# Attention and a gated FFN on one core: scores of one head paired with the row maximum of another, an exponential per head, and the FFN's matmuls dealt to half positions

## The chip, the core and the metric

One core of a Trainium2 chip. The metric is the device time of one execution in microseconds (us); lower is better. Engines: TensorE (PE; its weight loads are shown as PEld), VectorE (DVE), ScalarE (ACT), GpSimd (POOL) and SyncE (SP), which issues the transfers.

## What is computed

x is 4 x 1024 x 256. Cut to what matters:

```
xn = layernorm(x)
qkv = xn @ w_attn + b_attn                     # 16 heads of 16
q, k = rope(q), rope(k)                        # the angle goes by the head's number
attn = softmax(causal(q @ k^T)) * 256 ** -0.5
s = (attn @ v) @ w_proj + b_proj
h = silu(xn @ Wg^T) * (xn @ Wu^T)              # 1024 inner rows, weights dequantised from integers
g = silu(h @ Wd^T)
out = x + s * g
```

## The kernel before

Work goes in 4 batches of 4 slots. A slot g (0 to 15, s within its batch) is 4 heads. After about 95 us of set-up, each slot has a head loop and a tail. All engines run their own hand-written order and meet at semaphores.

**The head loop** has 12 steps k. A step is one tile of 128 keys against a chunk c of up to 512 queries; the widths n are 512, 384, 256, 128 (c = 0), then 512 four times, then 512, 384, 256, 128 (c = 1). With 4 heads a step there are 48 positions i, or 24 pairs of heads p. In the queue of TensorE, for each pair p (`pe_batch`):

- **scores, ST** (L772): two matmuls of n columns, one for each head of the pair, in row halves 0 and 1 of the array (50 rows each), into banks 0 and 1. They first wait until the exponential of the pair before has read both banks;
- **maxima, MX** (L672): two matmuls of the next slot's scores the other way round (queries down, keys across), in halves 0 and 1 (48 rows). DVE takes each one's row maximum (L976 without a mask, L973 with it); from the maxima come the shifts that the next slot's exponentials need (cs, ct). MX uses the NMB = 3 banks 2, 3, 4 in turn. The widths of MX are 384, 512, 256, 128, then 512, ...: in the first two steps they are not those of ST;
- **FFN** (L720): a unit of 128 inner rows has a gate product G and an up product U of 6 terms, each cut in two row halves. Phase ph does half 0 of product ph beside half 1 of product ph-1; 9 phases of 6 terms make the 4 units of a slot. `FFN_AT` deals three terms to a pair. Ahead of an even phase TensorE waits until DVE has read G (`g_read`), ahead of an odd one until ACT has read U (`u_read`).

After the pairs of step k comes **PV** of step k-1 (L696): 4 heads in 4 column groups, 2 passes. ACT does one exponential for a pair (L556, 2n columns), and in the third, sixth, ... step a tanh of G (L567), the copy of U (L518), and a few others; DVE does `gated` (L1015) after the tanh, and the transposes of the PV bank (L994) and reciprocals; with s = 0 also the statistics of the next batch, with s = 2 two gate products. POOL masks the diagonal steps (L440) and does the products of a unit (`pool_hid`).

**The tail**: the q and k products P of slot g+3 (L645), the last PV, the transpose of the shifts, and the FFN's down product (L708), before which the last unit's hid must be there.

Of the kernel before, what the change touches and what calls it, by code (L numbers as in the profile page):

```python
# [32 lines left out]
KEEP_STEPS = (3, 4, 6, 7)  # L33
# [53 lines left out]
assert MXH == NPOS and MXH % NMB == 0  # L87
# [31 lines left out]
def build(nc, x, w_attn, b_attn, w_proj, b_proj, gate_w, gate_scale, up_w, up_scale, down_w, down_scale,  # L119
# [3 lines left out]
    with ctx:  # L123
# [74 lines left out]
        st = ctx.enter_context(nc.psum_tensor("st", [P, 2, CH], F32))  # L198
        bank = [st[:, i, :] for i in range(2)] + [ctx.enter_context(nc.psum_tensor(f"bank{i}", [P, CH], F32)) for i in range(2, 8)]
# [81 lines left out]
        EXP0, PV0, O0, PAIR0 = 1, PR, 1, NC  # L281
# [149 lines left out]
        def pool_batch(pool, b, last):  # L431
            for s in range(SLOTS):
                g = SLOTS * b + s
                for k in range(NSTEP):
                    if diagonal(k):

                        pool.wait_ge(exp_done, count(EXP0 + HP * (NSTEP * g + k + 1)))
# [108 lines left out]
        def act_batch(act, b, last):  # L546
            for s in range(SLOTS):
                g = SLOTS * b + s
                for k in range(NSTEP):
                    _, n = step_tokens(k)  # L550
                    for pair in range(HP):
                        p = HP * k + pair
                        act.wait_ge(st_done, count(NPOS * g + 2 * p + 2))
                        if pair == 0:
                            act.wait_ge(pv_done, count(NSTEP * g + k + 1))
                        nc.scalar.activation(prob[:, k % PR, 2 * pair:2 * pair + 2, 0:n], st[:, :, 0:n], ACT.Exp).then_inc(exp_done, 1)  # L556
                        if k % 3 == 2 and pair == 0:

                            n_u = UNITS * g + k // 3
                            act.wait_ge(g_done, count(n_u + 1))  # L560
                            act.wait_ge(g_read, count(n_u + FREE))
                            if s == 0 and k == 2:
                                act.wait_ge(zg_done, count(4 * b + FREE))
                            if s == 2 and k in (5, 8):
                                act.wait_ge(gate_done, count(4 * b + k // 3 + FREE))
# [641 lines left out]
```

## Time and profile before

| | us |
|---|---|
| median of 3 runs | 1061.87 (1057.92 to 1064.39) |
| the profiled execution, its own time | 1068.21 |
| its span, from the first instruction to the last | 1066.4 |
| granted clock of TensorE over the span | 0.918 of full speed |
| head loops of the 16 slots together | 745 |

Each row of the profile is one group, one wait or one merged stretch of instructions; L772 is line 772 of the kernel. Busy time of matmuls is modelled at their ends, so spacings between starts say more than durations.

### The profile page before, as it was taken

To read this page: it belongs to the slowest core of one execution; us is meant where nothing else is said; L and a number is where in the kernel's file an instruction comes from. 1 tells how busy PE (TensorE), PEld (TensorE's weight loads), DVE (VectorE), ACT (ScalarE), POOL (GpSimd) and SP (SyncE) were. 2 spreads that over 40 slices of the span, in tenths; PEclk is the share of its full clock that TensorE was granted. 3 is DMA by queue.
4 is the path that set the end of the run, shared out by engine and by line. 5 is a ranking of instruction groups with operands and counts; after the bars stand their busy time and mean duration, and the time that the engine had idled before them with its cause. 6 is when DMAs were issued, how large, how long until landed. Compare 5 with 4: busy or idle time off the path is not lost.

```text
span 1066.4 us, 20019 instructions
## 1 busy us (share of the span) xinstructions
PE 885.6 (83%) x6024; PEld 530.5 (50%) x6024; DVE 685.6 (64%) x1830; ACT 441.0 (41%) x623; POOL 349.7 (33%) x388
## 2 busy tenths in 40 slices
PE   0865897989898888889888888888989898888886
PEld 0733363645457454544547445454638454444535
DVE  7875777576666676667576676657566756566114
ACT  0402535354441545445351454535352554445350
POOL 6300327224242235424232244513233342424232
PEclk9965999989999898999999899999999999998787
DMA  7332121120202212130202302030211202020001
GB/s 192 114 123 81 31 72 31 55 72 21 82 17 88 81 29 72 30 112 16 86 16 64 105 17 86 16 118 23 71 31 32 95 17 85 17 70 2 1 1 40
DMA packets 41647, 61.56 MB, mean 58 GB/s; under 512 B 10177, under 2 KB 26433, under 8 KB 39490
## 3 DMA queue, kind: packets, MB, share of 16 engines
q1 hardware_dynamic: 41538, 60.20, 18.1%
q8 instruction: 56, 0.92, 0.4%
q14 instruction: 53, 0.43, 0.1%
HBM read 38.68 MB, written 20.97 MB: 56 GB/s over the span
## 4 chain that ended last, share of the span: by engine, by line
PE 61%; DVE 13%; issue 11%; ACT 10%; DMA 1%; SPq 1%; DVEq 1%; POOL 1%; ACTq 0%; POOLq 0%
PE bank L720 16%; PE bank L696 14%; PE st L772 10%; PE bank L708 8%; ACT prob L556 7%; PE bank L672 5%; PE bank L645 4%; DVE gated L1015 3%; ACT th L567 2%; PE bank L837 2%; DVE bank L973 2%; DVE mx L976 2%; DVE mx L973 1%; SPq L305 1%; DMA qk_parts<-qks 1%
## 5 line engine op out<-in xcount | busy, mean ns | idle before, releaser
L556 ACT ACTIVATE prob<-st 128x1024 f32<-128x1024 f32 (+3 forms) x384 | 311.4, 811 | 442.8 <-PE st L772 439.3
L772 PE MATMUL st<-qs,ks 50*128 50x512 f32 (+3 forms) x768 | 177.6, 442 | 63.1 <-ACT prob L556 52.9
L440 POOL TENSOR_SCALAR_AFFINE_SELECT prob<-prob 128x512 f32<-128x512 f32 x128 | 81.4, 636 | 451.4 <-ACT prob L556 451.3
L772 PEld LDWEIGHTS st<-qs,ks 50*128 50x128 f32 x768 | 76.7, 192 | 261.0 <-ACT prob L556 169.1
L976 DVE TENSOR_REDUCE mx<-bank 128x1 f32<-128x512 f32 x248 | 159.5, 680 | 46.9 <-PE bank L672 46.1
L696 PE MATMUL bank<-prob,vals 128*32 128x512 f32 (+3 forms) x1536 | 183.3, 553 | 0.0
L973 DVE CUSTOM_DVE_ANT_0 bank<-bank,causal 128x384 f32<-128x384 f32 (+3 forms) x248 | 118.9, 512 | 82.5 <-PE bank L672 75.3
L973 DVE CUSTOM_DVE_ANT_0 bank<-bank,causal,mx 128x512 f32<-128x512 f32 (+3 forms) x248 | 129.9, 555 | 64.3 <-PE bank L672 58.4
L672 PE MATMUL bank<-ks,qs 48*128 48x384 f32 (+2 forms) x744 | 145.9, 384 | 19.1 <-DVE mx L973 10.5
L720 PE MATMUL bank<-xnF,wg 64*128 64x512 f32 x384 | 128.0, 444 | 18.0 <-DVE gated L1015 18.0
L720 PE MATMUL bank<-xnT,wg 64*128 64x512 f32 x384 | 127.9, 443 | 17.3 <-DVE gated L1015 17.3
L720 PE MATMUL bank<-xnF,wu 64*128 64x512 f32 x384 | 127.9, 443 | 0.4 <-ACT prod L518 0.2
L720 PE MATMUL bank<-xnT,wu 64*128 64x512 f32 x384 | 125.9, 437 | 2.4 <-ACT prod L518 2.4
L708 PE MATMUL bank<-wd,hid 128*128 128x256 f32 x768 | 100.6, 292 | 8.5 <-POOL hid L407 5.0
L708 PEld LDWEIGHTS bank<-wd,hid 128*128 128x128 f32 x768 | 97.8, 199 | 10.0 <-issue 5.6
L396 POOL TENSOR_TENSOR prod<-gated,prod 128x512 f32<-128x512 f32 x48 | 61.6, 1284 | 121.9 <-ACT prod L518 121.4
L672 PEld LDWEIGHTS bank<-ks,qs 48*128 48x128 f32 x744 | 76.2, 199 | 34.3 <-DVE mx L973 17.9
L720 PEld LDWEIGHTS bank<-xnT,wg 64*128 64x128 f32 x384 | 73.7, 206 | 29.5 <-DVE gated L1015 25.6
L720 PEld LDWEIGHTS bank<-xnF,wg 64*128 64x128 f32 x384 | 73.2, 206 | 29.1 <-DVE gated L1015 25.7
L720 PEld LDWEIGHTS bank<-xnT,wu 64*128 64x128 f32 x384 | 71.4, 202 | 12.7 <-ACT prod L518 7.6
L720 PEld LDWEIGHTS bank<-xnF,wu 64*128 64x128 f32 x384 | 72.4, 205 | 9.8 <-ACT prod L518 3.9
L1015 DVE SCALAR_TENSOR_TENSOR gated<-th,bank 128x512 f32<-128x512 f32 x64 | 44.0, 687 | 45.9 <-ACT th L567 44.8
(117 smaller groups left out, 951.8 us busy)
## 6 DMA issues: line engine op xcount, KB each, us to landing
qk_parts<-qks SPq DMA_DIRECT2D x16, 1024.0 KB, 4.9
qs<-qk_parts SPq DMA_DIRECT2D x192, 64.0 KB, 2.3
ks<-qk_parts SPq DMA_DIRECT2D x192, 64.0 KB, 2.3
xin<-in_L_attn_x SPq DMA_DIRECT2D x8, 1024.0 KB, 5.8
out_y<-xin SPq DMA_DIRECT2D x16, 256.0 KB, 2.4
prob<-in_L_ffn_gate_w SPq DMA_DIRECT2D x1, 1024.0 KB, 7.1
prob<-in_L_ffn_up_w SPq DMA_DIRECT2D x1, 1024.0 KB, 9.5
gacc<-in_L_ffn_down_w SPq DMA_DIRECT2D x1, 1024.0 KB, 4.8
```

What stands on the lines that cost most here:

```text
L396: nc.gpsimd.tensor_tensor(prod[:, :], gated[:, :], prod[:, :], ALU.mult).then_inc(h_done, 1)
L440: nc.gpsimd.affine_select(out=own, in_=own, compare_op=ALU.is_ge, fill=0.0, base=0, pattern=[[0, GH], [1, P]], channel_multiplier=-1).then ...
L556: nc.scalar.activation(prob[:, k % PR, 2 * pair:2 * pair + 2, 0:n], st[:, :, 0:n], ACT.Exp).then_inc(exp_done, 1)
L645: mm = nc.tensor.matmul(bank[p_bank][:, :], wqk[:, w_part, k, s, :], xnT[:, x_part, k, c * CH:(c + 1) * CH], start=(k == 0 and n == 0), st ...
L672: nc.tensor.matmul(mx_bank(2 * tile + r, first)[:, 0:n], qs[par][at:at + KROWS, pair, i * P:(i + 1) * P], ks[par][at:at + KROWS, pair, c * ...
L696: mm = nc.tensor.matmul(bank[BANK_PV][32 * h:32 * h + 32, at:at + n], vals_all[:, v_at:v_at + BLK], prob[:, k % PR, h, 0:n], start=(j == 0 ...
L708: mm = nc.tensor.matmul(bank[BANK_G + m][:, i * E:(i + 1) * E], hid[:, h_part, unit, tokens], wd[:, w_part, UNITS * (s % 2) + unit, :], st ...
L720: return nc.tensor.matmul(dst[:, :], w[own, w_part, kt, t * P:(t + 1) * P], rows, start=(r == 0 and f == 0), stop=(r == 1 and f == FTERMS ...
L772: nc.tensor.matmul(bank[BANK_ST + r][:, 0:n], ks[par][at:at + KDIM, pair, j * P:(j + 1) * P], qs[par][at:at + KDIM, pair, first:first + n] ...
L973: nc.vector.tensor_tensor_reduce(src, src, causal[:, CH - n:CH], 1.0, dst if c else LOWEST, ALU.add, ALU.max, dst).then_inc(mx_read, 1)
L976: nc.vector.tensor_reduce(dst, src, AX.X, ALU.max).then_inc(mx_read, 1)
L1015: nc.vector.scalar_tensor_tensor(out=gated[:, :], in0=th[:, :], scalar=1.0, in1=bank[BANK_G][:, :], op0=ALU.add, op1=ALU.mult).then_inc(g_ ...
```

## The change

- ST and MX of the same position i are issued next to each other: ST of head h = i % 4 in row half h % 2, MX in the other half. Each position has its own waits: for the exponential three positions back, and for the maximum two positions back, both ahead of the ST.
- MX tiles are reordered (3, 2, 1, 0 for 2, 3, 1, 0), so that ST and MX have the same width at every position; within a tile half 1 goes first.
- ST gets three banks (0, 1, 2), MX two (3, 4) for three.
- One exponential for each head (n columns) for one of each pair (2n columns): 48 a slot for 24.
- The FFN's 54 term pairs go to positions, two and one in turn, for three to a pair of heads. Tanh, gated, copy of U, gates and the last unit's hid have their places in lists by position; the last unit's hid starts at positions 45 and 46, not after the loop; POOL's part of it stands ahead of the mask of step 11.
- At i = 0 the waits for the z of the batch before and for the split of the next q and k stand ahead of the first ST, not behind it.

The diff, cut to its core (lines that begin with @@ say where):

```diff
-MX_TILES = [(c, i, pair) for c, tiles in ((0, (2, 3, 1, 0, 4, 5, 6, 7)), (1, (7, 6, 5, 4))) for i in tiles for pair in range(HP)]
+MX_TILES = [(c, i, pair) for c, tiles in ((0, (3, 2, 1, 0, 4, 5, 6, 7)), (1, (7, 6, 5, 4))) for i in tiles for pair in range(HP)]
...
-PHASE_AT = (0, 2, 5, 8, 11, 14, 17, 20, 22)
-FFN_AT = [[(ph, f) for ph in range(PHASES) for f in range(FTERMS) if PHASE_AT[ph] + f // 3 == p] for p in range(NPOS // 2)]
+PHASE_AT = (0, 4, 10, 15, 21, 26, 32, 37, 41)
+FFN_AT = [[(ph, f) for ph in range(PHASES) for f in range(FTERMS) if PHASE_AT[ph] + 2 * f // 3 == i] for i in range(NPOS)]
+TANH_AT = (7, 18, 29, 40)
+GATE_TANH_AT, GATE_AT = (14, 25), (16, 28)
+GATED_AT = (8, 19, 30, 41)
+UP_AT = (13, 24, 35)
+HID_AT = (45, 46)
...
-BANK_ST, BANK_MX, BANK_PV, BANK_G, BANK_U = 0, 2, 5, 6, 7
-NMB = 3
+BANK_ST, BANK_MX, BANK_PV, BANK_G, BANK_U = 0, 3, 5, 6, 7
+NST, NMB = 3, 2
-P_BANKS = (BANK_MX + (MXH - 3) % NMB, BANK_MX + (MXH - 2) % NMB)
+P_BANKS = (BANK_ST + (NPOS - 3) % NST, BANK_MX + (MXH - 2) % NMB)
...
-        EXP0, PV0, O0, PAIR0 = 1, PR, 1, NC
+        EXP0, PV0, O0, PAIR0 = NST, PR, 1, NC
...
@@ pool_batch: in step k
-                    if k % 3 == 0 and k:
-                        pool_hid(pool, g, k // 3 - 1)
+                    if k in (3, 6, 8):
+                        pool_hid(pool, g, (3, 6, 8).index(k))
+                    if k == NSTEP - 2:
+                        pool_hid(pool, g, UNITS - 1)
-                pool_hid(pool, g, UNITS - 1)
@@ act_batch
-                    for pair in range(HP):
-                        p = HP * k + pair
-                        act.wait_ge(st_done, count(NPOS * g + 2 * p + 2))
-                        nc.scalar.activation(prob[:, k % PR, 2 * pair:2 * pair + 2, 0:n], st[:, :, 0:n], ACT.Exp).then_inc(exp_done, 1)
+                    for h in range(GH):
+                        i = GH * k + h
+                        act.wait_ge(st_done, count(NPOS * g + i + 1))
+                        nc.scalar.activation(prob[:, k % PR, h, 0:n], bank[BANK_ST + i % NST][:, 0:n], ACT.Exp).then_inc(exp_done, 1)
+                        if i == HID_AT[1]:
+                            act_hid(act, g)
-                act_hid(act, g)
@@ pe_mx: one matmul a call, in the other row half
-        def pe_mx(pe, g, tile, par, first=False):
+        def pe_mx(pe, g, m, par, first=False):
+            (c, i, pair), r = MX_TILES[m // 2], 1 - m % 2
@@ pe_batch
-                        pe.wait_ge(exp_done, count(EXP0 + HP * NSTEP * g + p))
-                        for r in range(2):
-                            at = r * ROWG
-                            nc.tensor.matmul(bank[BANK_ST + r][:, 0:n], ...).then_inc(st_done, 1)
-                            if p == 0 and not (last and s >= 2):
-                                pe.wait_ge(split_done, count(NC * (g + 3)))
-                            pe_mx(pe, g + 1, p, 1 - par)
-                        for ph, f in FFN_AT[p]:
+                    for h in range(GH):
+                        i = GH * k + h
+                        pair, r = h // 2, h % 2
+                        pe.wait_ge(exp_done, count(NPOS * g + i + 1))
+                        if with_mx:
+                            if i == 0:
+                                if s == 0:
+                                    pe.wait_ge(z_done, count(4 * b + FREE))
+                                if not (last and s >= 2):
+                                    pe.wait_ge(split_done, count(NC * (g + 3)))
+                            pe.wait_ge(mx_read, count(MXH * (g + 1) + i + 1 - NMB))
+                        at = r * ROWG
+                        nc.tensor.matmul(bank[BANK_ST + i % NST][:, 0:n], ...).then_inc(st_done, 1)
+                        if with_mx:
+                            pe_mx(pe, g + 1, i, 1 - par)
+                        for ph, f in FFN_AT[i]:
@@ dve_batch
-                        if k % 3 == 2 and h == 1:
-                            dve_half(dve, g, k // 3)
+                        if i in GATED_AT:
+                            dve_half(dve, g, GATED_AT.index(i))
+                        if i == HID_AT[0]:
+                            dve_hid(dve, g, s, UNITS - 1)
-                dve_hid(dve, g, s, UNITS - 1)
```

## Rows read from the trace of the kernel before

**Rows 1.** The page: TensorE busy, and the chain that ended last, by engine.

```profile
PE 885.6 (83%) x6024; PEld 530.5 (50%) x6024; DVE 685.6 (64%) x1830; ACT 441.0 (41%) x623; POOL 349.7 (33%) x388
...
PE 61%; DVE 13%; issue 11%; ACT 10%; DMA 1%; SPq 1%; DVEq 1%; POOL 1%; ACTq 0%; POOLq 0%
```

**Rows 2.** Waits of TensorE: who, for whom, us in total, times, longest.

```profile
PE st L772 <- ACT prob L556: 52.9, 94, 1.1
PE bank L720 <- DVE gated L1015: 35.3, 48, 0.9
...
PE bank L672 <- DVE mx L973: 10.5, 14, 2.9
```

**Rows 3.** Timeline, slot 7, steps 4 and 5: start, us, engine, idle before.

```profile
529.84 0.50 PE L772 MATMUL st<-qs,ks 50*128 50x512 f32 x2 [0.21 <-ACT prob L556]
...
530.18 0.40 PE L672 MATMUL bank<-ks,qs 48*128 48x512 f32 x2
...
530.41 1.03 ACT L556 ACTIVATE prob<-st 128x1024 f32<-128x1024 f32 x1 [0.62 <-PE st L772]
530.41 0.40 PE L720 MATMUL bank<-xnF,wu 64*128 64x512 f32 x1
...
530.61 1.29 DVE L976 TENSOR_REDUCE mx<-bank 128x1 f32<-128x512 f32 x2 [0.45 <-PE bank L672]
530.65 0.39 PE L720 MATMUL bank<-xnF,wu 64*128 64x512 f32 x1
...
531.57 0.50 PE L772 MATMUL st<-qs,ks 50*128 50x512 f32 x2
...
533.13 0.68 ACT L567 ACTIVATE th<-bank,gsh 128x512 f32<-128x512 f32 x1
...
533.29 0.50 PE L772 MATMUL st<-qs,ks 50*128 50x512 f32 x2 [0.98 <-ACT prob L556]
...
533.95 0.69 DVE L1015 SCALAR_TENSOR_TENSOR gated<-th,bank 128x512 f32<-128x512 f32 x1 [0.33 <-ACT th L567]
...
534.69 0.49 PE L720 MATMUL bank<-xnF,wg 64*128 64x512 f32 x1 [0.67 <-DVE gated L1015]
...
535.66 1.07 PE L696 MATMUL bank<-prob,vals 128*32 128x512 f32 x8
...
536.66 0.50 PE L772 MATMUL st<-qs,ks 50*128 50x512 f32 x2
```

**Rows 4.** Timeline of TensorE, slot 7: where steps 0, 4, 8, 9 begin and end.

```profile
513.19 0.50 PE L772 MATMUL st<-qs,ks 50*128 50x512 f32 x2
...
528.11 0.50 PE L772 MATMUL st<-qs,ks 50*128 50x512 f32 x2
...
544.14 0.50 PE L772 MATMUL st<-qs,ks 50*128 50x512 f32 x2
...
547.27 0.79 PE L720 MATMUL bank<-xnF,wg 64*128 64x512 f32 x1 [0.66 <-DVE gated L1015]
...
550.66 0.45 PE L772 MATMUL st<-qs,ks 50*128 50x384 f32 x2
...
559.04 0.64 PE L696 MATMUL bank<-prob,vals 128*32 128x256 f32 x8
```

**Rows 5.** Groups by line and shape: count, busy us, mean ns, idle before.

```profile
L556 ACT ACTIVATE prob<-st 128x512 f32<-128x512 f32 x64 | 38.2, 597 | 41.7 <-PE st L772 41.3
...
L976 DVE TENSOR_REDUCE mx<-bank 128x1 f32<-128x512 f32 x248 | 159.5, 680 | 46.9 <-PE bank L672 46.1
```

**Rows 6.** Busy time in the head loops of all 16 slots; slots 4, 6, 7.

```profile
336.56:387.96 51.40, 41.10 (x273) 22.22 (x273) 36.70 (x110) 25.18 (x35) 17.66 (x20) 0.90 0.23 73
...
455.95:503.38 47.43, 40.13 (x274) 20.39 (x273) 34.22 (x89) 24.95 (x34) 15.86 (x19) 0.93 0.19 64
513.19:559.04 45.85, 39.54 (x273) 19.99 (x272) 31.80 (x87) 23.33 (x31) 15.38 (x19) 0.93 0.18 55
...
sum 744.99, PE 635.45 PEld 322.33 DVE 503.34 ACT 386.60 POOL 281.84; mean PE 39.72 PEld 20.15 DVE 31.46 ACT 24.16 POOL 17.61
```

More of the change, by code:

```diff
@@ L567, in act_batch @@
+                            t = UNITS * (s % 2) + unit
                             nc.scalar.activation(th[:, :], bank[BANK_G][:, :], ACT.Tanh, scale=gsh[:, t:t + 1]).then_inc(th_done, 1)
-                        if pair == 1 and s == 0 and k in KEEP_STEPS:
-                            act_keep(act, b, KEEP_STEPS.index(k))
-                        if pair == 1 and k % 3 == 0 and k:
-                            act_up(act, g, s, k // 3 - 1)
-                        if pair == 0 and s == 2 and k in (3, 6):
-                            act.wait_ge(g_read, count(UNITS * g + k // 3 + FREE))
-                            act_tanh(act, b, 0, k // 3 - 1, th[:, :])
+                        if s == 0 and i in KEEP_AT:
+                            act_keep(act, b, KEEP_AT.index(i))
@@ L576, in act_batch @@
+                        if i in UP_AT:
+                            act_up(act, g, s, UP_AT.index(i))
+                        if s == 2 and i in GATE_TANH_AT:
+                            m = GATE_TANH_AT.index(i)
+                            act.wait_ge(g_read, count(UNITS * g + m + 1 + FREE))
+                            act_tanh(act, b, 0, m, th[:, :])
+                        if i == HID_AT[1]:
+                            act_hid(act, g)
                 more = not (last and s >= SLOTS - 3)
@@ L660, in mx_bank @@
             return bank[m % 4] if first else bank[BANK_MX + m % NMB]
-        def pe_mx(pe, g, tile, par, first=False):
-            c, i, pair = MX_TILES[tile]
+        def pe_mx(pe, g, m, par, first=False):
+            (c, i, pair), r = MX_TILES[m // 2], 1 - m % 2
             n = min((i + 1) * P - c * CH, CH)
-            if not first:
-                pe.wait_ge(mx_read, count(MXH * g + 2 * tile + 2 - NMB))
-            elif tile >= 2:
-                pe.wait_ge(mx_read, 2 * tile - 2)
-            for r in range(2):
-                at = r * ROWG
-                nc.tensor.matmul(mx_bank(2 * tile + r, first)[:, 0:n], qs[par][at:at + KROWS, pair, i * P:(i + 1) * P],
-                                 ks[par][at:at + KROWS, pair, c * CH:c * CH + n], start=True, stop=True).then_inc(mx_done, 1)
+            if first and m >= 4:
+                pe.wait_ge(mx_read, m - 3)
+            at = r * ROWG
+            nc.tensor.matmul(mx_bank(m, first)[:, 0:n], qs[par][at:at + KROWS, pair, i * P:(i + 1) * P],
+                             ks[par][at:at + KROWS, pair, c * CH:c * CH + n], start=True, stop=True).then_inc(mx_done, 1)
         def pe_ct(pe, g):
@@ L887, in _ @@
             pe.wait_ge(k0_in[0], 16 * LOADS)
-            for m in range(4 * HP):
+            for m in range(4 * GH):
                 pe_mx(pe, 0, m, 0, True)
             pe.wait_ge(qk1_in[0], 16 * 2 * LOADS)
-            for m in range(4 * HP, NMX):
+            for m in range(4 * GH, MXH):
                 pe_mx(pe, 0, m, 0, True)
@@ L970, in dve_mx @@
                 if c:
-                    dve.wait_ge(mx_read, count(MXH * g + 2 * MX_TILES.index((0, i, pair)) + r + 1))
+                    dve.wait_ge(mx_read, count(MXH * g + 2 * MX_TILES.index((0, i, pair)) + 2 - r))
                 dve.sem_inc(held_dve, 1)
```

50 lines of the change are left out of this document (22 added, 28 removed).

## Prediction

> **What bounds the kernel now.** I read four views, in this order. The chain that ended last says which engine to look at: TensorE carries 61% of it, DVE 13%, ACT 10%, and "issue" 11% [rows 1]. So the span is TensorE's order of work plus what it waits for. The page's busy share of 83% is no measure of how full it is, since matmuls overlap at their ends.
>
> The waits of TensorE name the stalls: 52.9 us in 94 waits for the exponential that must empty the ST banks, 35.3 us in 48 waits for DVE's read of G, three a slot, and only 10.5 us for masked maxima, set-up included [rows 2].
>
> The timeline shows both stalls. ST of a pair starts at 529.84, its exponential at 530.41 and takes 1.03: 0.57 + 1.03 + 0.06 makes a loop of 1.65 us a pair whatever TensorE has to do [rows 3]. What it has to do is less: ST to MX 0.34, MX to FFN 0.23, and a pair of half-row FFN matmuls every 0.235 (530.41, 530.65), so 1.27 us with three terms. At 531.57 comes the other stall: a pair without FFN terms waits 0.98 for the exponential, and then TensorE stands until 534.69 for tanh (533.13) and gated (533.95). A PV of 512 columns holds TensorE 1.0 us (535.66 to 536.66) [rows 3].
>
> The head loops are where all this happens: 745 us of the span, 46.6 a slot [rows 6]. In slot 7 steps 0 to 3 take 14.9, steps 4 to 7 16.0, step 8 6.5, steps 9 to 11 8.4 [rows 4].
>
> Third term, the clock. Slot 7's loop ran at a granted clock of 0.93 and slot 4's at 0.90 [rows 6]: stretches at 1.2 in place of 2.4 GHz. One begins in step 8, behind 3.1 us (544.14 to 547.27) in which TensorE had two ST and two MX pairs and a wait: its next FFN matmul takes 0.79 where that after the same wait in step 5 takes 0.49 [rows 3, 4]. Step 8 is made like step 5, but takes 6.52 against 5.09 (531.57 to 536.66) [rows 3, 4]. So a dip costs some 1.4 us.
>
> **The change, part by part.**
>
> *TensorE's own work does not shrink.* ST and MX ran two halves beside each other before and do so after; with widths matched the columns are the same. A wide position costs 0.235 for the pair (0.34 when it starts behind a wait or a PV), and 1.125 FFN terms on average, 0.26. A PV and the changes around it cost 1.0 + 0.1. Wide steps so need 4 x 0.5 + 1.2 = 3.2 us of TensorE. A loop comes to some 34 us: narrow pairs I take at 0.15 to 0.19 (weight loads), FFN 54 x 0.235 = 12.7, eleven PVs 10, ST and MX 9.5, waits' restarts 1 to 2.
>
> *ST's three banks* take the exponential out of TensorE's way. An exponential of 512 columns takes 0.60 [rows 5]; position i waits for that of i-3, issued three positions (over 1.5 us) before. The 52.9 us go, to nearly nothing. The price is on ACT: 2 x 0.60 - 1.03 = 0.17 for each pair, 384 x 0.17 = 65 us more busy, 4.1 a slot. ACT had 24.2 busy in 46.6 [rows 6], so it has 28 in 41 and hides it; it does come ahead of the tanh, which then waits for one exponential of 0.60 and not for one of 1.03.
>
> *MX's two banks* put DVE in the way instead. A maximum starts 0.43 behind its matmul (530.18 to 530.61) and takes 0.645 (two in 1.29) [rows 3]. TensorE may be one maximum ahead of the one DVE works on. Before, a pair could be issued with one maximum outstanding, three after it; now it is one, and two. Whatever else stands in DVE's queue, gated 0.69, a transpose 0.71 with its reciprocal 0.25 [rows 3], now stops TensorE two positions later: behind the wait stand ST, all FFN terms and PV, and behind ST the exponentials.
>
> *The FFN's places.* Product G ends at positions 7, 18, 29, 40; the next even phase begins at 10, 21, 32. Between them lie three ST/MX pairs and a PV: 3 x 0.235 + 1.0 = 1.7, against the chain tanh 0.68, gated 0.69, up to 0.6 for the exponential in hand and as much for the maximum ahead of gated, 2.0 to 2.6. Before, one pair and no PV lay between. So the wait of 0.7 falls to 0.3 to 0.9 and what is left is shared with the maxima's wait. U's copy (positions 13, 24, 35, phase at 15, 26, 37) has the one exponential and 0.68 ahead of it and about 0.6 of cover: 0.4 to 0.7 of wait appears three times a slot, bounded below by nothing.
>
> *The walk.* I wrote down the three queues position by position with these prices. Steps 4 and 5 as the example, from 0 at position 16: 17 at 0.5, 18 at 1.2 (maximum 16 released), 19 at 1.8, PV 3 (128 wide), 20 at 2.6; 21 at 3.1 (waits for maximum 19), G's wait ends at 3.8; 22 at 4.4; 23 at 5.1, behind the transpose; PV 4, and step 6 begins at 7.0. The steps come to 3.6, 3.3, 3.3, 3.3, 2.6, 4.4, 3.9, 3.3, 3.6, 3.3, 3.3 and 1.6 up to the last PV of the loop, 39.5 together. Set against slot 7 [rows 4]: steps 0 to 3 13.5 for 14.9; 4 to 7 14.2 for 16.0; 8 3.6 for 6.5; the rest 8.2 for 8.4. Steps 4 to 7 are ruled by DVE: 16 x 0.645, two gated and a transpose with reciprocal make 12.6, TensorE's own is 11.6.
>
> *What the walk leaves out.* ST starts 0.1 later behind a PV where nothing else hides it, 0.8 a slot. Twice as many waits in TensorE's queue: between nothing (met already) and the 0.11 by which a restart is dearer, 48 x 0.11 = 5 a slot; nearer to nothing, since a spacing of 0.235 shows weights loaded ahead, and I take 0.8. So 41.1 a slot, 658 in 16. To that come:
> - the first slot of a batch, 51.4 against 45.85 in slot 7 [rows 6], for reasons that stay (DVE ends the batch before; ST 0 now waits too): about 13 over four;
> - statistics with s = 0, DVE busy 36.7 for 31.8 [rows 6], half of it exposed now: 5;
> - gates with s = 2, 34.2 for 31.8 [rows 6], now in the way, and ST 0 behind the split: 10;
> - the last slot has no MX and is free of DVE: -4;
> - dips that stay outside batch starts, 8 at 1.4: 11. The longest stretch with little work falls from 3.1 to about 1.5 us, so most should go.
>
> Together 693 for 745: 52 us less. Tails stay (same instructions); the earlier hid of the last unit is hidden behind P, and in the three slots without P the mask of step 11 now stands behind POOL's part of it, so I count nothing. Set-up: same. The profiled execution goes from 1068 to 1016, the median of 1062 to 1010.
>
> **The rivals.**
>
> *The clock falls more often.* TensorE now meets two waits at each position and stands 0.2 to 0.9 us at many. For it: dips come behind little work and a wait, in all but few slots [rows 4, 6]. Against it: no stretch of the walk is as thin as the 3.1 us that brought one. At 1.4 us each the gain of 52 is gone with 37 dips more than the 8; with five a slot, 80, it is 72 x 1.4 = 101 dearer than forecast: 1111 for the median.
>
> The Trainium skill speaks for this rival (TensorE: Matmul & The Clock Gate, section "A second HAM failure mode: psum-queue depth-cycling"): a kernel that cycled its matmuls through PSUM banks idled briefly so often that the clock kept falling and rising. No row of the kernel before shows a dip from short waits alone.
>
> *DVE becomes the bound.* With half of DVE's other work exposed more than in the walk, or its releases 0.1 us later at each position (48 x 0.1 = 4.8 a slot), the loops take 46 a slot and the gain is gone: 1062, give or take 10. For it: DVE has 31.5 of busy time a slot [rows 6], the walk leaves it 9 us in 41. Against it: it has idle 46.9 us before the unmasked maxima alone [rows 5], and PVs give it time to catch up.
>
> *ST and MX do not run beside each other.* They have 50 and 48 rows, other weights, other banks. Then 48 more matmuls of 0.1 to 0.235, 9.5 us a slot, of which the stalls hide half: 46 a slot or more, 1062 to 1085. Against it: the gate and up matmuls of different products already go in pairs 0.00 apart, every 0.235 [rows 3].
>
> *More than forecast.* No dips left and the walk's waits half hidden (TensorE's 34 is the floor): 37 to 38 a slot, 955 to 985.
>
> **How the numbers follow.** Forecast (a gain between 2 and 8%) 0.60, more than forecast 0.13, DVE the bound 0.12, clock 0.08, side by side fails 0.07. The likeliest gives 1010. The range: the walk's own error, 2 us a slot, gives 978 to 1042; down to 970 takes in half of the larger gains, up to 1066 the DVE case and the upper end of the waits' price. About 0.06 lie below and 0.13 above. Within 1% (1051 to 1072, which is what repeated runs of this kernel can tell) 0.14, slower 0.12, faster 0.74.
>
> **What the next profile would show.** ST's wait for the exponential under 5 us; waits of TensorE for maxima (L973, L976) up from 10 to 60 or 80; the wait for gated 15 to 30, for U's copy some 15 to 25; 768 exponentials, 376 us; ST and MX starting within 0.1 of each other; loops of 41 to 45 a slot, at a clock of 0.94 or more. I am wrong if the loops' clock is at or below 0.92, if a wide step without a DVE extra takes more than 3.5 us, or if ST and MX start 0.2 apart.

## The result and the profile after

The changed kernel takes 1030.68 us (median of 4 executions, 1028.71 to 1034.87), the kernel before on the same chips 1063.13 (1057.92 to 1065.64): a ratio of 0.971 (0.966 to 0.976), 32 us less. The forecast was 1010, its range 970 to 1066. The profiled executions stand 39.0 apart (1068.21 to 1029.18): that of before lay 5.1 over its median and that of after 1.5 under its own, so 6.6 us of the miss lie in the execution that was taken as the base. One execution of a later kernel (e3) took 1517 us where its other three took 996 to 998, and is left out of its ratio.

The page of the changed kernel, the rows that answer to [rows 1]; the last one is the exponential's line (busy us, mean ns of one | idle before, and its releaser):

```profile
PE 878.4 (86%) x6024; PEld 531.9 (52%) x6024; DVE 705.4 (69%) x1830; ACT 487.4 (47%) x1007; POOL 347.5 (34%) x388
...
PE 67%; DVE 14%; issue 11%; ACT 2%; DMA 2%; SPq 1%; DVEq 1%; POOL 1%; POOLq 0%; ACTq 0%
...
L561 ACT ACTIVATE prob<-bank 128x512 f32<-128x512 f32 (+3 forms) x768 | 361.1, 491 | 360.3 <-PE bank L784 351.4
```

ACT has 50 us more of exponentials (361.1 for 311.4; forecast 65) and all but left the chain, 10% to 2%. DVE stayed in it. The waits of TensorE in the changed kernel (us, times, longest), against [rows 2]:

```profile
PE bank L784 <- DVE mx L981: 47.7, 97, 2.9
...
PE bank L784 <- DVE mx L984: 17.5, 37, 1.4
PE bank L701 <- POOL prob L444: 10.7, 6, 2.4
PE bank L784 <- DVE qks L956: 5.2, 3, 1.7
...
PE bank L784 <- DVE th L1094: 4.6, 3, 1.6
PE bank L725 <- ACT prod L523: 4.1, 14, 0.8
PE bank L725 <- DVE gated L1023: 4.0, 20, 0.8
...
PE bank L784 <- ACT prob L561: 0.6, 3, 0.2
```

The wait for the exponential fell from 52.9 to 0.6 and that for gated from 35.3 to 4.0. In their place stand 134 waits of ST and MX for a maximum (L981 with the mask, L984 without), 65.2 us.

The head loops of the changed kernel, slots 4 to 7 and 15, and the sum of all sixteen (length, busy of PE, PEld, DVE, ACT, POOL, granted clock, share of the DMAs, GB/s), against [rows 6]:

```profile
329.10:377.28 48.18, 40.85 (x273) 21.68 (x273) 36.05 (x109) 28.05 (x58) 15.97 (x19) 0.93 0.23 75
388.65:430.60 41.95, 37.65 (x274) 18.67 (x273) 32.50 (x87) 25.87 (x54) 24.62 (x26) 1.00 0.19 62
445.30:491.87 46.57, 41.44 (x273) 22.68 (x273) 33.99 (x88) 27.45 (x56) 15.28 (x18) 0.89 0.17 60
501.70:543.66 41.96, 37.69 (x273) 18.59 (x273) 32.54 (x87) 25.87 (x54) 15.03 (x18) 1.00 0.19 59
...
967.77:1001.25 33.48, 30.73 (x225) 16.69 (x224) 6.22 (x11) 24.06 (x54) 15.04 (x18) 1.00 0.00 1
sum 694.49, PE 616.95 PEld 316.50 DVE 508.76 ACT 426.82 POOL 272.31; mean PE 38.56 PEld 19.78 DVE 31.80 ACT 26.68 POOL 17.02
```

Slots 1, 3, 5, 7, 9 and 11 take 41.9 to 42.0 at a clock of 1.00 (2.4 GHz throughout); slot 13 takes 42.9 at 0.96. In the kernel before slot 7 had 45.85 at 0.93. The last slot, which has no MX matmuls and no maxima to wait for, takes 33.48.

Steps 4 and 5 of slot 7 in the changed kernel (start, us, idle before), against [rows 3]:

```profile
516.17 0.49 PE L784 MATMUL bank<-qs,ks 50*128 50x512 f32 x1
516.17 0.49 PE L677 MATMUL bank<-ks,qs 48*128 48x512 f32 x1
...
516.73 2.61 DVE L984 TENSOR_REDUCE mx<-bank 128x1 f32<-128x512 f32 x4 [1.51 <-PE bank L677]
...
517.82 0.40 PE L725 MATMUL bank<-xnF,wg 64*128 64x512 f32 x1
...
518.50 0.68 ACT L573 ACTIVATE th<-bank,gsh 128x512 f32<-128x512 f32 x1
518.51 0.43 PE L701 MATMUL bank<-prob,vals 128*32 128x128 f32 x8
...
519.32 0.69 DVE L1023 SCALAR_TENSOR_TENSOR gated<-th,bank 128x512 f32<-128x512 f32 x1
...
520.06 0.50 PE L725 MATMUL bank<-xnF,wg 64*128 64x512 f32 x1 [0.17 <-DVE gated L1023]
...
523.16 0.50 PE L784 MATMUL bank<-qs,ks 50*128 50x512 f32 x1
```

ST and MX start together (within 0.1 us of each other at 660 of the 720 positions that have both). DVE reads four maxima in a row in 2.61, 0.65 each. The two steps take 6.99; the walk had 7.0.

The matmuls behind gated wait 0.17 where they waited 0.67. The last term of G starts at 517.82 and tanh at 518.50, beside a PV. In the kernel before, the last term of G and the PV behind it were these:

```profile
530.88 0.39 PE L720 MATMUL bank<-xnF,wg 64*128 64x512 f32 x1
531.21 0.42 PE L696 MATMUL bank<-prob,vals 128*32 128x128 f32 x8
```

and tanh came at 533.13 [rows 3], 2.25 behind that term in place of 0.68, because it stood behind the exponential of the next pair. Over the first three units of all slots the median of this distance is 2.35 before and 0.69 after, and that from the last term of G to the next product's first term in the same bank is 3.9 before and 3.0 after.

Of the 39.3 us by which the span is shorter, the loops give 50.5 (745.0 to 694.5) and start and end 1.5. The 15 stretches from the end of a loop to the next slot's first ST, the tails, take 12.8 back (199.9 to 212.7). Where: the end of the tail of slot 5, changed kernel.

```profile
442.01 1.57 PE L653 MATMUL bank<-xnT,wqk 128*128 128x512 f32 x6
445.30 0.49 PE L784 MATMUL bank<-qs,ks 50*128 50x512 f32 x1 [1.72 <-DVE qks L956]
```

In the kernel before, ST of that slot starts at 455.95, as the last matmuls of P end, and only MX waits. Now it stands 1.72 behind them.

### The profile page after: what moved, and what is told of

It is laid out like the page before. It is cut to its first block, busy times and chain, and to the rows that moved or that the text cites. A ratio compares the mean times of both kernels' runs of the same rounds, so it can differ in the third digit from the quotient of the medians.

```text
span 1027.1 us, 21405 instructions
## 1 busy us (share of the span) xinstructions
PE 878.4 (86%) x6024; PEld 531.9 (52%) x6024; DVE 705.4 (69%) x1830; ACT 487.4 (47%) x1007; POOL 347.5 (34%) x388
## 4 chain that ended last, share of the span: by engine, by line
PE 67%; DVE 14%; issue 11%; ACT 2%; DMA 2%; SPq 1%; DVEq 1%; POOL 1%; POOLq 0%; ACTq 0%
PE bank L725 18%; PE bank L784 14%; PE bank L701 13%; PE bank L713 9%; PE bank L677 6%; PE bank L653 4%; DVE mx L984 3%; PE bank L845 2%; DVE mx L981 2%; DVE bank L981 2%; DVE gated L1023 2%; SPq L309 1%; ACT prod L523 1%; DMA qk_parts<-qks 1%; DVE gacc L1016 1%
## 5 line engine op out<-in xcount | busy, mean ns | idle before, releaser
L561 ACT ACTIVATE prob<-bank 128x512 f32<-128x512 f32 (+3 forms) x768 | 361.1, 491 | 360.3 <-PE bank L784 351.4
L784 PE MATMUL bank<-qs,ks 50*128 50x512 f32 (+3 forms) x768 | 306.0, 413 | 83.2 <-DVE mx L981 47.7
L677 PE MATMUL bank<-ks,qs 48*128 48x512 f32 (+3 forms) x768 | 316.5, 432 | 4.7 <-DVE mx L981 4.7
L784 PEld LDWEIGHTS bank<-qs,ks 50*128 50x128 f32 x768 | 142.5, 190 | 297.4 <-DVE mx L981 126.7
L984 DVE TENSOR_REDUCE mx<-bank 128x1 f32<-128x512 f32 x256 | 167.0, 681 | 51.0 <-PE bank L677 49.3
L701 PE MATMUL bank<-prob,vals 128*32 128x512 f32 (+3 forms) x1536 | 165.8, 504 | 10.7 <-POOL prob L444 10.7
L981 DVE CUSTOM_DVE_ANT_0 bank<-bank,causal 128x512 f32<-128x512 f32 (+3 forms) x256 | 125.2, 504 | 66.7 <-PE bank L677 57.8
L981 DVE CUSTOM_DVE_ANT_0 bank<-bank,causal,mx 128x512 f32<-128x512 f32 (+3 forms) x256 | 135.1, 556 | 44.7 <-PE bank L677 38.4
L677 PEld LDWEIGHTS bank<-ks,qs 48*128 48x128 f32 x768 | 146.6, 196 | 21.3 <-DVE mx L981 9.8
L725 PE MATMUL bank<-xnT,wg 64*128 64x512 f32 x384 | 141.0, 424 | 1.9 <-DVE gated L1023 1.5
L725 PE MATMUL bank<-xnT,wu 64*128 64x512 f32 x384 | 138.9, 418 | 1.5 <-ACT prod L523 1.3
L725 PEld LDWEIGHTS bank<-xnF,wg 64*128 64x128 f32 x384 | 72.2, 199 | 10.6 <-DVE gated L1023 7.1
L981 DVE DVE_READ_ACCUMULATOR2_ANT mx<- 128x1 f32 x512 | 72.6, 142 | 0.0
```

The lines of the kernel that those rows point to most:

```text
L561: nc.scalar.activation(prob[:, k % PR, h, 0:n], bank[BANK_ST + i % NST][:, 0:n], ACT.Exp).then_inc(exp_done, 1)
L677: nc.tensor.matmul(mx_bank(m, first)[:, 0:n], qs[par][at:at + KROWS, pair, i * P:(i + 1) * P], ks[par][at:at + KROWS, pair, c * CH:c * CH ...
L701: mm = nc.tensor.matmul(bank[BANK_PV][32 * h:32 * h + 32, at:at + n], vals_all[:, v_at:v_at + BLK], prob[:, k % PR, h, 0:n], start=(j == 0 ...
L725: return nc.tensor.matmul(dst[:, :], w[own, w_part, kt, t * P:(t + 1) * P], rows, start=(r == 0 and f == 0), stop=(r == 1 and f == FTERMS ...
L784: nc.tensor.matmul(bank[BANK_ST + i % NST][:, 0:n], ks[par][at:at + KDIM, pair, j * P:(j + 1) * P], qs[par][at:at + KDIM, pair, first:firs ...
L981: nc.vector.tensor_tensor_reduce(src, src, causal[:, CH - n:CH], 1.0, dst if c else LOWEST, ALU.add, ALU.max, dst).then_inc(mx_read, 1)
```

## The experiments

Twelve kernels. Ratios are against the kernel before on the same chip, where its median was between 1056.6 and 1063.1 us. So a difference of a few us between two kernels that ran on different chips is read as an effect only where their profiles show where it lies.

| run | what it is | median us | ratio (95%) |
|---|---|---|---|
| e1_mask_first | after, one thing moved on POOL | 1030.70 | 0.976 (0.972 to 0.980) |
| e2_short_max | after, maxima over 128 columns | 969.92 | 0.918 (0.911 to 0.924) |
| e3_banks_2_3 | after, ST 2 banks, MX 3 | 998.18 | 0.943 (0.939 to 0.948) |
| e4_ffn_by_pairs | after, FFN and the rest at the old places | 1144.77 | 1.082 (1.078 to 1.087) |
| e5_places_alone | before + the new places | 1019.73 | 0.962 (0.959 to 0.965) |
| e6_exp_alone | before + one exponential a head | 1057.67 | 0.998 (0.995 to 1.000) |
| e7_less_on_dve | e3 + less in DVE's way + ST 0 ahead | 965.99 | 0.912 (0.909 to 0.914) |
| e8_pairs_3_mx_banks | e4 with banks 2 and 3 | 1105.51 | 1.043 (1.039 to 1.047) |
| e9_pairs_less_on_dve | e5 + less in DVE's way | 1017.01 | 0.960 (0.955 to 0.965) |
| e10_3_2_less_on_dve | e7 with banks 3 and 2 | 1008.92 | 0.952 (0.948 to 0.957) |
| e11_filler | before + 18 more matmuls a slot | 1044.56 | 0.985 (0.980 to 0.990) |
| e12_st0_first | e3 + ST 0 ahead of the slot's waits | 990.01 | 0.934 (0.928 to 0.940) |

### The changed kernel, one part undone or moved

**e1_mask_first.** POOL's part of the last hid goes back behind the mask of step 11:

```diff
-                    if k == NSTEP - 2:
-                        pool_hid(pool, g, UNITS - 1)
...
+                pool_hid(pool, g, UNITS - 1)
```

> The changed kernel with POOL's part of the last unit's hid (step 11) put back behind the mask of step 11; nothing else differs. Theory A (the tails of the slots, 12.8 us longer than before the change, grew because the last PV waits for a mask that stands behind POOL's products): TensorE's six waits of PV for the mask, 10.7 us, fall under 1 us, the down product waits some 5 us for hid again in the three slots without P, and the time is 4 to 8 us under the changed kernel's 1031, so 1023 to 1027. Rival B (the tails are set by the exponential and hid chain of ACT and DVE, POOL's order hides in it): no more than 1 us, 1030.

Nothing moved: 1030.70 for 1030.68. The wait of the last PV for the mask did fall, 10.7 to this row:

```profile
PE bank L700 <- POOL prob L444: 4.8, 6, 1.4
```

and the tails with s = 1 fell from 14.7 to 13.8, some 3 us together. The loops took 699 for 694.5 in the profiled execution, most of it in slots 10, 12 and 14 at a lower granted clock (0.92 for 1.00 in slot 12), which is no answer to the mask. So the times do not show the 3 us. A wait of six times is not worth its own sum.

**e2_short_max.** DVE reads the last 128 columns of each maxima bank in place of up to 512, so the row maxima are those of 128 keys only; everything else stays.

```diff
-            src = mx_bank(m, first)[:, 0:n]
+            src = mx_bank(m, first)[:, n - P:n]
+            n = P
```

> The changed kernel, but DVE takes each maximum over 128 columns and not over all n (the output is not the reference's); TensorE's work is unchanged. Theory A (in the changed loop TensorE stands behind DVE's release of the two MX banks): an unmasked maximum falls from 0.65 to about 0.3 us, the waits of TensorE for maxima (70 us) to a few, a loop of slots 1 and 3 from 42.0 to 35 to 36 us, the time to 930 to 960. Rival B (the loop is at TensorE's own rate, or at ACT's with 48 exponentials): loops stay above 40, the time above 1010.

969.92, 61 us less, between what the two theories expected. The loop of slot 7 in this kernel, and its largest wait of TensorE for a bank of maxima:

```profile
463.80:503.10 39.30, 35.88 (x275) 19.22 (x275) 21.36 (x87) 25.46 (x54) 15.08 (x18) 1.00 0.19 63
```
```profile
PE bank L784 <- DVE mx L982: 30.3, 63, 2.3
```

With DVE at 21.4 in place of 32.5 busy, the loops of s = 1 and 3 give 2.6 (41.9 to 39.3; expected were 35 to 36), and those with s = 2, which have extra DVE work, give 5 to 7. All loops together come to 643.1, 51 less; another 10.6 lie ahead of the first slot, in the set-up (94.1 to 83.5), which reads maxima too. So DVE's work costs time, but not one for one. The unmasked maxima make 2.4 us of waits now, the masked ones still 30.3: two banks are few even for short reads.

**e3_banks_2_3.** The split of banks turned round; P takes two of MX's banks, as in the kernel before.

```diff
-BANK_ST, BANK_MX, BANK_PV, BANK_G, BANK_U = 0, 3, 5, 6, 7
-NST, NMB = 3, 2
-P_BANKS = (BANK_ST + (NPOS - 3) % NST, BANK_MX + (MXH - 2) % NMB)
+BANK_ST, BANK_MX, BANK_PV, BANK_G, BANK_U = 0, 2, 5, 6, 7
+NST, NMB = 2, 3
+P_BANKS = (BANK_MX + (MXH - 3) % NMB, BANK_MX + (MXH - 2) % NMB)
```

> The changed kernel with the banks dealt the other way: two for ST, three for MX as before the change. Theory A (DVE is what TensorE waits for, an exponential of 0.6 us is short enough for two ST banks): waits for maxima fall by half or more, waits for exponentials come back with under 20 us, loops 40 to 41 us for 42.0, the time 1005 to 1025. Rival B (the three ST banks are what brought the gain): the waits for exponentials come back with 40 us or more, the time 1045 to 1065.

998.18: 32.5 us better than the change, more than expected. Its waits of TensorE:

```profile
PE bank L784 <- ACT prob L561: 18.4, 50, 0.6
...
PE bank L784 <- DVE mx L984: 7.5, 16, 1.0
...
PE bank L784 <- DVE mx L981: 5.7, 10, 1.8
```

The exponential costs 18.4 with two banks in place of 0.6 with three; the maxima cost 13.2 with three in place of 65.2 with two. Loops take 663.3. The last slot, without maxima, is 2.4 longer than with three ST banks (35.84 for 33.48): ST's third bank has a worth, and it is small.

**e4_ffn_by_pairs.** The pairing, the exponential per head and banks 3 and 2 stay; FFN terms go back to three at even positions, and tanh, gated, U's copy and the gates to their old places.

```diff
-PHASE_AT = (0, 4, 10, 15, 21, 26, 32, 37, 41)
+PHASE_AT = (0, 4, 10, 16, 22, 28, 34, 40, 44)
-TANH_AT = (7, 18, 29, 40)
-GATED_AT = (8, 19, 30, 41)
-UP_AT = (13, 24, 35)
+TANH_AT = (9, 21, 33, 45)
+GATED_AT = (9, 21, 33, 45)
+UP_AT = (15, 27, 39)
```

> The changed kernel with the FFN's terms, tanh, gated, copy of U and the last hid in their old places by pairs of heads (three terms at each even position of a phase, phases 12 positions apart for two); pairing, exponentials and banks as in the changed kernel. Theory A (the places of the FFN removed the waits for gated and the stretches in which the clock fell): the waits for gated come back with 20 to 35 us, the clock of the loops falls from 0.96 to 0.93, the time is 1045 to 1065. Rival B (the gain is the exponentials' wait alone, the places are worth under 5 us): 1025 to 1036.

1144.77, 8% slower than before and 114 us over the change, far beyond what either theory expected. The waits of TensorE, and the loops of two slots of this kernel:

```profile
PE bank L723 <- DVE gated L1021: 58.6, 48, 2.2
...
PE bank L782 <- DVE mx L979: 56.6, 91, 2.9
```
```profile
282.60:335.87 53.27, 45.15 (x277) 24.97 (x277) 32.56 (x86) 25.92 (x54) 15.10 (x18) 0.81 0.14 47
553.80:599.47 45.67, 37.63 (x277) 20.17 (x277) 32.55 (x86) 26.05 (x54) 15.11 (x18) 1.00 0.16 54
```

These are slots 3 and 7: the same instructions, the other engines equally busy, and nearly the same waits of TensorE (8.1 us in 11 and 8.0 in 12). One takes 53.27 at a clock of 0.81, the other 45.67 at 1.00, so the lower clock goes with 7.6 us in a slot. At the new places the same pairing is granted 0.948 over the span, at the old ones 0.892. What decides between the two clocks in slots that wait alike, no run shows.

**e8_pairs_3_mx_banks.** e4 with e3's edit of the banks.

> The slow kernel (FFN by pairs of heads, 1145) with two ST banks and three MX banks. Theory A (it is slow because TensorE meets the waits for maxima and for gated one after the other, and the clock falls in them): waits for maxima fall from 74 to under 20 us, the clock rises from 0.89 to 0.92, the time is 1060 to 1100. Rival B (the three terms at every other position are what costs, by leaving positions with a pair of matmuls between two waits): within 15 us of 1145.

1105.51, above what was expected, 39 under e4, at a clock of 0.900. The maxima's waits fall to about 15, the exponential's rise to 31.9 and gated's to 65.2. So banks 2 and 3 help here as well, but the old places stay a loss whatever the split.

### The kernel before with one part alone

**e5_places_alone.** The pairs of the kernel before, its banks, its one exponential a pair; only the places are new. Two small ones move with them that the diff below does not show: POOL's part of the third hid (step 8 for 9) and `KEEP_AT`.

```diff
+PHASE_AT = (0, 4, 10, 15, 21, 26, 32, 37, 41)
+FFN_AT = [[(ph, f) for ph in range(PHASES) for f in range(FTERMS) if (PHASE_AT[ph] + 2 * f // 3) // 2 == p] for p in range(NPOS // 2)]
+TANH_AT, UP_AT = (3, 9, 14, 20), (6, 12, 17)
+GATED_AT = (8, 19, 30, 41)
```

> The kernel before with only the places of the FFN, tanh, gated, copy of U and the gates moved to those of the change (pair p takes what the change gives to positions 2p and 2p+1); pairs of ST and MX, one exponential for a pair and the banks stay. Theory A (the places are half of the gain: three pairs and a PV between the end of G and its next use cover tanh and gated, and the clock no longer falls): the waits for gated fall from 35 to under 12 us, the clock of the span rises from 0.92 to 0.94 or more, the waits for the exponential stay at 50 to 80 us, the time is 1015 to 1040. Rival B (the places pay only together with the three banks, the exponential's loop of 1.65 us a pair takes the place of the waits removed): 1050 to 1062.

1019.73: faster than the whole change. The loop of one of its slots with s = 3, and its waits:

```profile
496.30:538.50 42.20, 36.63 (x273) 19.09 (x272) 31.69 (x86) 23.72 (x31) 15.06 (x18) 1.00 0.19 61
```
```profile
PE st L776 <- ACT prob L559: 56.2, 142, 0.9
PE bank L724 <- ACT prod L521: 11.2, 16, 0.7
PE bank L724 <- DVE gated L1019: 10.9, 19, 0.8
```

The exponential's wait is as long as before, gated's is down from 35.3 to 10.9, and 8.6 of that is given back to U's copy. The waits are some 13 us less and the loops 46 less. The rest is in TensorE's own busy time: 602 us in the 16 loops for 635 [rows 6], in slot 7 36.6 for 39.5, at a clock of 1.00 for 0.93. Tanh starts 0.78 us (median) behind the last term of G, nearly as in the change; in e4, at the old places, 3.16.

**e6_exp_alone.** Two exponentials of n columns for one of 2n, each waiting for its own ST; two ST banks.

```diff
-                        nc.scalar.activation(prob[:, k % PR, 2 * pair:2 * pair + 2, 0:n], st[:, :, 0:n], ACT.Exp).then_inc(exp_done, 1)
+                        for r in range(2):
+                            nc.scalar.activation(prob[:, k % PR, 2 * pair + r, 0:n], st[:, r, 0:n], ACT.Exp).then_inc(exp_done, 1)
```

> The kernel before with one exponential a head in place of one a pair, nothing else: two ST banks, both exponentials waited for before the next pair. Theory A (the exponential is on TensorE's path before the change, and the fixed 0.17 us of a second instruction is paid there): a pair's loop grows from 1.65 to 1.75 to 1.82 us, 24 pairs in 16 slots make 30 to 55 us, the time 1085 to 1115, the wait for the exponential over 90 us. Rival B (ACT's start on the first head 0.1 us earlier pays for it): within 10 us of before, 1050 to 1070.

1057.67 (10 executions) for 1059.43: nothing, as rival B had it. Its timeline shows why:

```profile
524.92 0.50 PE L773 MATMUL st<-qs,ks 50*128 50x512 f32 x2 [0.22 <-ACT prob L557]
525.45 1.09 ACT L557 ACTIVATE prob<-st 128x512 f32<-128x512 f32 x2 [0.59 <-PE st L773]
...
526.65 0.50 PE L773 MATMUL st<-qs,ks 50*128 50x512 f32 x2
```

Both ST matmuls of a pair still start together, so the second exponential follows the first: the two take 1.09 for 1.03, begin 0.53 behind ST for 0.57, and the STs stand 1.73 apart, as in [rows 3]. That is neither the 0.17 more that theory A expected nor a gain. The wait for the exponential does rise, from 52.9 to 58.1; why the time doesn't show these 5 us is not known (the granted clock was 0.927 to 0.933 for 0.919 to 0.928 on the same chip). The split buys something only where ST is issued by the head.

**e9_pairs_less_on_dve.** e5 with the relief of DVE that e7 has (below), pairs and exponentials as before.

> The kernel before with the new places of the FFN (1020) and with DVE's other work moved as in the fastest version (transposes in the tail, gates at positions 3 and 13, statistics in the narrow steps), but ST and MX by pairs of heads, one exponential a pair, two ST and three MX banks. Theory A (beside the places, ST beside MX with an exponential a head is worth what it takes out of the exponential's loop, and DVE's places pay mostly there): 1000 to 1012, waits for the exponential still 50 us or more, loops of slots 1 and 3 at 40.5 to 41.4. Rival B (what made the fastest version was DVE's relief and the places, the pairing nothing): 965 to 985.

1017.01, over what was expected (slots 1 and 3 take 43.4, not 40.5 to 41.4) and at most 3 under e5, which is not clear of the noise. The wait for the exponential is still 53.7 in 138, and those for maxima are 21 us in all, as in e5. In the pair structure moving DVE's work changes no wait.

**e11_filler.** The kernel before, with the MX pair of p = 5, 11, 17 issued four times over: the same numbers into the same bank, no new wait.

```diff
+            for n_extra in range(extra):
+                for r in range(2):
+                    at = r * ROWG
+                    nc.tensor.matmul(mx_bank(2 * tile + r, first)[:, 0:n], qs[par][at:at + KROWS, pair, i * P:(i + 1) * P], ...)
...
-                            pe_mx(pe, g + 1, p, 1 - par)
+                            pe_mx(pe, g + 1, p, 1 - par, extra=3 if p in (5, 11, 17) else 0)
```

> The kernel before with matmuls for nothing: the MX pair of p = 5, 11 and 17 is done four times over (same operands, same bank, the last one counts), 0.7 us of work in the wait for gated, in the stretch in which the clock falls. Theory A (the clock falls for want of work there, and a dip costs 1.4 us): the granted clock rises from 0.92 to 0.94 or more, step 8 of slots 3, 7, 11 takes 5.1 and not 6.5, the time falls by 10 to 30 us, 1030 to 1050. Rival B (the clock falls for the wait itself, or the extra work only delays): clock 0.93 or less, 1058 to 1075.

1044.56, 16 us less than before with more work: a ratio of 0.985, small but clear of noise. Added are 18 matmuls a slot (none in the last slot), in three places, each in half of the rows and of 512 columns; those at p = 5 have 256. Step 8 of slot 7 in this kernel begins and ends with the first and last row:

```profile
539.82 0.50 PE L777 MATMUL st<-qs,ks 50*128 50x512 f32 x2
...
541.90 0.86 PE L673 MATMUL bank<-ks,qs 48*128 48x512 f32 x6
...
542.95 0.49 PE L725 MATMUL bank<-xnF,wg 64*128 64x512 f32 x1
543.92 1.07 PE L701 MATMUL bank<-prob,vals 128*32 128x512 f32 x8
544.91 0.45 PE L777 MATMUL st<-qs,ks 50*128 50x384 f32 x2
```

It takes 5.09 in place of 6.52 [rows 4]: the first FFN matmul behind the wait takes 0.49, not 0.79, and the extra matmuls lie where TensorE stood for gated anyway. The part of the step behind the wait, in the kernel before and in this one (granted clock third from the end):

```profile
547.27:550.66 3.39, 3.39 (x14) 1.19 (x14) 1.34 (x4) 0.20 (x1) 1.24 (x2) 0.53 0.00 0
```
```profile
542.95:544.91 1.96, 1.96 (x16) 0.76 (x14) 1.49 (x4) 0.20 (x1) 1.24 (x2) 1.00 0.00 0
```

The same work takes 3.39 at a clock of 0.53 and 1.96 at 1.00. Step 8 of slots 3 and 11 falls to 5.09 as well; in slot 8 it has become 6.49. The clock over the span is 0.937 to 0.943, for 0.919 to 0.930 on the same chip.

### Towards a better version

**e7_less_on_dve.** e3, and the following moved: the second turn of the shifts from position 1 into the tail; gates to positions 3 and 13; statistics to 10 to 17; ACT's part of the last hid behind the last exponential; the mask ahead of POOL's part; and ST 0 ahead of the waits for z and the split.

```diff
-GATE_TANH_AT, GATE_AT = (14, 25), (16, 28)
-HID_AT = (45, 46)
-STATS_AT = range(13, 13 + 3 * NJ, 3)
+GATE_TANH_AT, GATE_AT = (1, 10), (3, 13)
+HID_AT = (45, 47)
+STATS_AT = range(10, 10 + NJ)
...
-                        if s and (k, h) == (0, 1):
-                            dve_turn(dve, g - 1, s - 1, 1)
+                if s < SLOTS - 1:
+                    dve_turn(dve, g, s, 1)
```

> The bank split two for ST and three for MX (998), and DVE's other work taken out of the places where TensorE waits for its maxima: the transposes of the slot before in the tail, the two gate products at positions 3 and 13 for 16 and 28, the statistics in the narrow steps; the mask of step 11 ahead of POOL's hid and ScalarE's hid behind the last exponential; the first ST ahead of the waits for z and the split. Theory A (what is left over 33 to 35 us in a loop is DVE's queue): loops of s=2 from 44.7 to 40, others from 39.7 to 39, the waits of PV for the mask from 13 us to under 5, the time 970 to 985. Rival B (TensorE's own order sets 39.7, DVE's places are hidden by three banks): 993 to 1003.

965.99 (964.82 to 966.80), the fastest of all and better than expected, 64.7 under the change and 8.8% under before, at a clock of 0.967. The loops with s = 2 come to 41.6 (expected 40), those with s = 1 and 3 to 39.2. Its waits of TensorE:

```profile
PE bank L778 <- ACT prob L560: 21.5, 56, 0.6
...
PE bank L778 <- DVE mx L981: 5.2, 6, 2.3
```

**e10_3_2_less_on_dve.** e7 with banks 3 and 2. The first ST uses a bank of P's then, so it stays behind the slot's waits.

> The fastest version (966) with the bank split of the change, three for ST and two for MX, and so with the waits for z and the split ahead of the first ST (its bank is one of P's). Theory A (the second MX bank missing costs TensorE a wait at most positions of the wide steps, whatever DVE is relieved of): waits for maxima 40 us or more, the time 990 to 1005. Rival B (two MX banks hurt only through the gates, transposes and statistics): 966 to 978.

1008.92, dearer than expected: 43 us over e7, and still 22 under the change. Its waits:

```profile
PE bank L783 <- DVE mx L980: 42.4, 92, 3.0
...
PE bank L783 <- DVE mx L983: 7.8, 30, 0.4
```

Moving DVE's other work out of the way took only 15 of the 65 us off the maxima's waits; the third bank takes them to under 10 (e7). What makes them is in the main the number of banks.

**e12_st0_first.** e3 with only the first ST ahead of the waits for z and the split.

```diff
+                        if with_mx and i:
+                            pe.wait_ge(mx_read, count(MXH * (g + 1) + i + 1 - NMB))
                         nc.tensor.matmul(bank[BANK_ST + i % NST][:, 0:n], ...).then_inc(st_done, 1)
...
-                            pe.wait_ge(mx_read, count(MXH * (g + 1) + i + 1 - NMB))
```

> The changed kernel with two ST and three MX banks (998), and ST of position 0 ahead of the waits for z and the split, as before the change; only MX of position 0 waits for them. Theory A (the change lengthened the tails because the first ST now stands behind those waits): the tails of s = 1 and s = 3, up to the first ST, fall from 15.1 and 24.8 us to 13 and 23.2, 9 to 11 us in all, and the time falls by as much, 987 to 991. Rival B (the wait only changes its place: MX 0 waits in the loop for what ST 0 waited for in the tail, and the exponential that starts earlier is worth nothing): the tails fall, the loops behind them grow by the same, the time 995 to 1001.

990.01, 8.2 under e3, as that theory had it. Tails fall from 15.1 to 13.3 with s = 1 and mostly from 24.8 to 23.2 with s = 3; 3 us come back in the loops (666.5 for 663.3). The end of the tail of slot 5:

```profile
425.58 1.57 PE L653 MATMUL bank<-xnT,wqk 128*128 128x512 f32 x6
427.08 0.49 PE L779 MATMUL bank<-qs,ks 50*128 50x512 f32 x1
```

## Why the prediction held, and came out 20 us short

- **The loops.** Forecast 693, measured 694.5. The walk's 41.1 a slot came out at 41.95: steps 0 to 3 took 14.5 (forecast 13.5), 4 to 7 14.5 (14.2), the rest 13.0 (11.8), which is 0.9 more than the 1.6 that was set aside beside the walk. With 16 x 41.95 = 671.2 the sum is 671.2 + 15.9 (s = 2, forecast 10) + 15.0 (s = 0, forecast 18 with the statistics) - 8.5 (last slot, forecast -4) + 0.9 (slot 13) = 694.5. The 11 us of dips outside batch starts did not come in the slots with s = 1 or 3, but for slot 13 (0.96); slot 6 with its 0.89 has some in its 46.6. So that the sum is right to 1.5 us is partly luck, errors that cancel: the steps were 13 dearer and s = 2 6 dearer, the dips, s = 0 and the last slot cheaper.
- **ST's three banks take the exponential out of the way.** Right: 52.9 to 0.6. (The loop of a pair before was put at 1.65; the STs of [rows 3] stand 1.73 and 1.72 apart.) That this needed the third bank was not examined, and it is wrong: with two, the wait is 18.4 (e3), since issue by the head already starts each ST when its own bank is free.
- **MX's two banks put DVE in the way.** Right in place and size (60 to 80 forecast; 65.2, or 69.9 with set-up). Undone by one bank, 32.5 us (e3 against the change) or, by my estimate without the effect of ST 0, 43 - 8 = 35 (e10 against e7 and e12).
- **The FFN's places.** The waits for gated and U's copy were put at 15 to 30 and 15 to 25 and are 4.0 and 4.1. In e5 they are 10.9 and 11.2, and in e2, with the short maxima, 11.8 and 10.0: in the change they are hidden by the maxima's waits. That the places would be worth most is what the prediction did not see. Alone they give 40 us (e5), more than the whole change, and without them the rest of the change loses 8% (e4). The prediction took it that no PV lay between the end of G and its next use before the change; one did (531.21), and two pairs of heads (531.57 and 533.29). What became shorter is the way from the last term of G to tanh. It is the tanh's place that I hold for the cause, but no run moves the tanh alone. Of the 40, some 13 are waits; the rest goes with the clock, which was read from busy time and not isolated. The price of 1.4 us for a dip is borne out by e11 (1.43).
- **"Tails stay ... so I count nothing"** is the term that was wrong: they cost 12.8. The prediction itself noted that ST 0 now waits for z and the split, and priced it within the loops of two kinds of slot; yet it ends ahead of the loop, as idle time of 1.72 (s = 1) or 1.50 to 1.64 (s = 3) at the end of six tails. The three with s = 1 are 5.3 us longer, those with s = 3 3.1 (that of slot 7 had 1.56 of such idle time before, too). e12 takes ST 0 out of the wait and gives 8 us back. Another 4.5 are in the tails of slots 4, 8 and 13 (11.4, 11.7 and 10.4 for 9.9, 9.9 and 9.2), where the clock was 0.84 to 0.86 for 1.00 before. The mask behind POOL's hid was suspected: it has 0.9 us in each tail with s = 1, and nothing in the time of the kernel (e1).
- **The base.** 1068 was taken as typical of the profiled run and 6 subtracted; the pair of profiles differed by 39.0 and the medians by 32.4.

Of the rivals, *ST and MX do not run beside each other* is refuted (median of the starts 0.00 apart). *The clock falls more often* is refuted for the change (0.948 for 0.918, 134 waits or not), but holds for e4: 0.892, and slower than before. The Trainium skill (TensorE: Matmul & The Clock Gate, section "A second HAM failure mode: psum-queue depth-cycling") describes a kernel whose clock keeps falling and rising because its matmuls, cycling through PSUM banks, leave short idle times. Here short waits did not suffice for that: slots 5 and 7 of the changed kernel meet nine for maxima each, 3.6 us in all, and are granted 1.00. In e4 the clock fell in most slots, beside waits of up to 2.2 us for gated; but its slots 3 and 7 wait alike and were granted 0.81 and 1.00, so what brings it is not shown. *DVE becomes the bound* is half true: shorter reads give 51 us in the loops and 10.6 in the set-up (e2), but as a lack of a bank rather than of time, since with three banks the same DVE work fits in 40.0 a slot (e3).

What stays open: how much of e7's gain over e12, 24 us, belongs to which of its moves (13 of the 19 that lie in the loops are in the four slots with s = 2, which have the gate products, partly with a higher clock); what the tanh's place is worth alone; and why banks 3 and 2 with the relief of DVE (e10) still wait 50 us when DVE is 32 busy in 41.

Put together, from 1060: places alone -40; pairing by heads on top of them +11 with banks 3 and 2, and -22 with banks 2 and 3; ST 0 ahead -8; the other moves of e7, most of them DVE's work, -24. The +11 do not lie in the loops: these are 5 us shorter in the change than in e5 (694.5 for 699.1), but the tails are 10 longer (212.7 for 202.9) and start and end 3. Moving DVE's work is worth at most 3 us where heads go in pairs (e9) and some 24 where they don't: each part's worth depends on which wait ends last.

## What to carry to other kernels

Divide banks by who empties them and how regularly: here the third bank belonged to the engine with other work in its queue (DVE, 0.65 a read and 0.7 for gated between), not to the one that wins the most visible wait. When an order is rewritten, look at what the first instruction of each stage now stands behind: a wait hoisted over one matmul left TensorE idle for 1.5 to 1.7 us at each of six stages, and putting it back gave 8 us. Where an engine must answer before a bank can be used again, look at what stands ahead of its first instruction (here tanh, behind an exponential that had nothing to do with it). And try the cheapest part of a change alone: moving the FFN's places gave more than the whole.

## What the runs showed of the hardware

- Extra matmuls made a kernel faster: 18 more a slot saved 16 us of 1061. In step 8 of slot 7 they lie in a stretch in which TensorE had otherwise little to do, and behind it the granted clock was 1.00 (2.4 GHz) for 0.53 without them (e11).
- Two slots of the same instructions, with the same waits, took 45.67 and 53.27 us in one execution, at a granted clock of 1.00 and 0.81 (e4).
- Cutting an exponential of 1024 columns in two costs ACT 1.09 for 1.03 on the timeline of e6, and nothing that the time of the kernel shows.
- Two matmuls of 50 and 48 rows, with other weights and other moving data, in the two row halves, start 0.00 apart (516.17 in slot 7) and run beside each other: the next matmul starts 0.33 later.
